# Second cross attention of a Perceiver: scores and weighing by halves of the keys, context turned over six steps

## The chip, the cores and the metric

One core of a Trainium2 chip. The metric is device time in microseconds (us) of one launch, the median of several runs. Engines are called as in the profile: PE (TensorE matmuls), PEld (its weight loads), DVE (VectorE), ACT (ScalarE), POOL (GpSimd), SP (SyncE, which here issues DMAs).

## The reference, cut to what matters

A Perceiver of two layers: cross attention, self attention and experts, twice, each added to `x` (8 x 64 x 256). The change lies in the second layer's cross attention over a context of 8 batches x 1601 keys x 192 values, with 16 heads of 64:

```python
def _L1_xattn_ref(x, context, g_x, b_x, g_c, b_c, Wq, Wk, Wv, Wo):
    xn, cn = layer_norm(x, g_x, b_x), layer_norm(context, g_c, b_c)
    q, k, v = ((a @ W).reshape(B, -1, H, DH).transpose(0, 2, 1, 3)
               for a, W in ((xn, Wq), (cn, Wk), (cn, Wv)))
    attn = softmax(einsum('bhid,bhjd->bhij', q, k) / sqrt(DH))
    out = einsum('bhij,bhjd->bhid', attn, v)
    return out.transpose(0, 2, 1, 3).reshape(B, N, H * DH) @ Wo
```

## The kernel before, in words

`stage_l1_cross` folds the key weights into the queries, so that scores are taken against the normalised context itself, and weighs the context itself, so that the value weights `Wv` and then `Wo` are applied at the end. It has three blocks: one that makes the folded queries (`qAh`, `qAl`, `qSB` and the 64-row `q5`, all fp16), the loop, and an end.

**The loop** (L2787 to L2949) has 64 steps: 8 batches of 8 groups of 128 query rows. A step `t` works on 1601 keys in two halves: half 0 is 8 tiles of 128 keys, half 1 is 5 tiles, 577 keys, of which the last tile has 65. The context of a batch stands in two slots: `c16` (keys on partitions, high and low fp16 parts, read by the weighing) and `ct`, its transpose (read by the scores).

- PE, `score(t, h)` (L2826): five passes of query parts, each with two matmuls: 512 and 512 keys in half 0, 512 and 65 in half 1. The passes with `q5` use 64 rows. It waits until an older score's bank has been read (`exped`), and at the first step of a batch until the last tiles of that half are turned into `ct` (`turned_tile`): tiles 6 and 7 for half 0, 11 and 12 for half 1.
- PE, `weigh(t)` (L2843): 13 tiles x 3 matmuls (L2852, L2854, L2855) of 193 or 192 columns, half 0 then half 1. Each half waits until its transposed exponentials have landed (`e_turned`).
- PE's order: `score(t, 0)`, `score(t, 1)`, `weigh(t - 2)`, per step.
- DVE: maximum of each half (L2907), the shift (L2911, needs both), the low fp16 half of the exponentials (L2916). Between the shift and the low half of half 0 it does the tile work of the next batch's context: statistics (L2616, L2618) and splitting (L2922, L2923).
- ACT: exponentials of both halves, twice each (L2892 fp32, L2893 fp16), the scaled output of three steps earlier (L2871, L2872), and the normalising of the next batch's tiles (L2881, L2882).
- POOL: the reciprocal root for those tiles (L2628 to L2635).
- SP, one queue, in program order: `turn_exps(t, h)` (L2803) transposes both fp16 parts of a half's exponentials by DMA (16 blocks of 128x128 for half 0, 10 for half 1); `turn_tile` (L2680) transposes one tile of the next batch's context (three blocks), at most two in flight; `load_context` (L275) loads the raw context of the batch after next in two parts, behind tiles 6 and 12.

Which tile is worked on in which step of a batch is set by `coming_tiles` (L2792), with the 13 tiles spread over five steps: `later=0` (statistics and root) in steps 0 to 4, `later=2` (normalise, split, turn) in steps 2 to 6, as 3, 3, 2, 3, 2 tiles. The last batch has none. SP's order in a step:

```python
if t:
    turn_exps(t - 1, 1)
for m in coming_tiles(t, 2):
    turn_tile(sp, j, m)
    if j + 1 < B and m in (SPLIT - 1, KT - 1):
        load_context(sp, j + 1, 0 if m < KT - 1 else 1)
turn_exps(t, 0)
```

**The end** (L2951 on): SP first loads `wvA`, two halves of `wvB` and `wo` (together 2 MiB), then the next stage's weights. PE turns the outputs in jobs (L2994), applies `Wv` (`values`, L3008 and L3012, waiting for `wv_loaded`) and `Wo` (L3021).

Of the kernel before, what the change touches and what calls it, by code (L numbers as in the profile page):

```python
# [10 lines left out]
F32 = mybir.dt.float32  # L11
F16 = mybir.dt.float16
# [5 lines left out]
P = 128  # L18
B, N, D = 8, 64, 256
# [3 lines left out]
M, CD = 1601, 192  # L23
KT = -(-M // P)
MP = KT * P
TAIL = M - (KT - 1) * P
CB = CD - P
# [45 lines left out]
class Core:  # L73
# [23 lines left out]
    def sem(self, name):  # L97
        self.sems.append(self.nc.alloc_semaphore(name=name))
        return self.sems[-1]
# [154 lines left out]
class L1CrossWeights:  # L254
# [18 lines left out]
    def load_context(self, sp, j, part):  # L273
        tiles = slice(0, self.SPLIT) if part == 0 else slice(self.SPLIT, KT)
        sp.dma_start(self.raw[:, tiles, :], self.core.dram["c_ctx"][j, :, :].rearrange("(n p) k -> p n k", p=P)[:, tiles, :])\  # L275
            .then_inc(self.raw_loaded[part], 16)
# [2279 lines left out]
def stage_l1_cross(core, ready, coming, after):  # L2556
# [10 lines left out]
    nc, d = core.nc, core.dram  # L2567
    DH = 64
    W = H * DH
    PR = H // 2  # L2570
    HN = H * N
    G = HN // P
    VW = CD + 1
    SCALE = float(DH) ** -0.5
    halves = [slice(0, N), slice(N, P)]
# [7 lines left out]
    STEPS = B * G  # L2583
    HALF = [range(0, 8), range(8, KT)]
# [4 lines left out]
    ONE = 15  # L2589
    HI = ONE + 1  # L2590
    LO = ONE + VW

    with ExitStack() as ctx:
        sb = lambda name, shape, dt=F32, to=ctx: to.enter_context(nc.sbuf_tensor(f"l1x_{name}", shape, dt))
        sem = lambda name: core.sem(f"l1x_{name}")

        aA, aB = sb("aA", [P, B, G, P]), sb("aB", [P, B, G, CB])
        gcol, bcol, gscale = sb("gcol", [P, 2]), sb("bcol", [P, 2]), sb("gscale", [P, 2])
        lctx = ctx.enter_context(ExitStack())
        lsb = lambda name, shape, dt=F32: sb(name, shape, dt, lctx)  # L2600
        qAh, qAl = lsb("qAh", [P, B, HN], F16), lsb("qAl", [P, B, HN], F16)
        qSB = lsb("qSB", [P, B, HN], F16)
        q5 = lsb("q5", [DH, B, HN], F16)
        w_loaded = sem("w_loaded")
# [35 lines left out]
        gscaled = sem("gscaled")  # L2640


        c16 = lsb("c16", [P, 2, KT, LO + CB + CD], F16)
        ch, cl = c16[:, :, :, 0:LO + CB], c16[:, :, :, LO + CB:LO + CB + CD]
        ct = ready.ct

# [7 lines left out]
        eT = [ready.spare, lsb("eT", [P, 2 * KT, P], F16)]  # L2654
# [9 lines left out]
        shifted, weighed, rdenned, out_taken = sem("shifted"), sem("weighed"), sem("rdenned"), sem("out_taken")  # L2664

        e_turned = [[sem(f"e_turned{h}{k}") for k in range(2)] for h in range(2)]
# [9 lines left out]
        def turn_tile(sp, j, m):  # L2676
            nth = j * KT + m
            turned_tile(sp, nth - 2)
            sp.wait_ge(c_lo.sem, c_lo.at(j, m))
            sp.dma_start(ct[:, j % 2, m, :].rearrange("p (c k) -> p c k", k=P), c16[:, j % 2, m, HI:HI + 3 * P],  # L2680
                         transpose=True).then_inc(turned[nth % 2], 16)
# [5 lines left out]
        with ExitStack() as pctx, nc.Block() as block:  # L2687
# [6 lines left out]
            @block.sync  # L2694
            def _(sp):
                for columns, name in ((gcol, "L1_xattn_g_c"), (bcol, "L1_xattn_b_c")):
                    values = d[name].rearrange("(k o) -> k o", o=1)
                    sp.dma_start(columns[:, 0:1], values[0:P, :]).then_inc(w_loaded, 16)
                    for half in halves:
                        sp.dma_start(columns[half, 1:2], values[P:CD, :]).then_inc(w_loaded, 16)  # L2700

                sp.wait_ge(q_done, PR)
                for m in range(KT):
                    turn_tile(sp, 0, m)
                    if m in (SPLIT - 1, KT - 1):
                        load_context(sp, 1, 0 if m < KT - 1 else 1)
# [81 lines left out]
        with ExitStack() as pctx, nc.Block() as block:  # L2788
            bank = lambda what, n: pctx.enter_context(nc.psum_tensor(f"l1x_{what}_loop", [P, n, 512], F32))
            psS, psO = bank("psS", 6), bank("psO", 2)  # L2790

            coming_tiles = lambda t, later: [m for m in range(KT) if m * 5 // KT == t % G - later] if t < STEPS - G else []  # L2792
            block_of = lambda m, lo: m + 8 * lo if m < 8 else 16 + m - 8 + (KT - 8) * lo
            scores_of = lambda u: psS[:, u % 3 * 2:u % 3 * 2 + 2, :].rearrange("p c n -> p (c n)")[:, 0:KEYS[u % 2]]

            @block.sync
            def _(sp):
                def turn_exps(t, h):
                    first, blocks = 16 * h, ROOM[h] // P * 2
                    sp.wait_ge(e_split, 2 * t + h + 1)  # L2800
                    if t >= 2:
                        sp.wait_ge(weighed, t - 1)
                    sp.dma_start(eT[t % 2][:, first:first + blocks, :],  # L2803
                                 e16[h][t % 2][:, :, :].rearrange("p a n -> p (a n)"),
                                 transpose=True).then_inc(e_turned[h][t % 2], 16)

                for t in range(STEPS):
                    j = t // G + 1
                    if t:
                        turn_exps(t - 1, 1)  # L2810
                    for m in coming_tiles(t, 2):
                        turn_tile(sp, j, m)
                        if j + 1 < B and m in (SPLIT - 1, KT - 1):
                            load_context(sp, j + 1, 0 if m < KT - 1 else 1)
                    turn_exps(t, 0)
                turn_exps(STEPS - 1, 1)

            @block.gpsimd
# [5 lines left out]
            @block.tensor  # L2824
            def _(pe):
                def score(t, h):  # L2826
                    u, b, cols = 2 * t + h, t // G, slice(t % G * P, (t % G + 1) * P)
                    if t % G == 0:
                        for m in (HALF[h][-2], HALF[h][-1]):
                            turned_tile(pe, b * KT + m)  # L2830
                    if u >= 3:
                        pe.wait_ge(exped, u - 2)
                    passes = ((qAh, 0, P), (qAh, 2 * P, P), (qAl, 0, P), (qSB, P, P), (q5, P, DH))
                    for i, (q, x, rows) in enumerate(passes):
                        for c in range(2):
                            ms = HALF[h][4 * c:4 * c + 4]
                            keys = P if ms[-1] < KT - 1 else TAIL
                            ins = pe.matmul(psS[:, u % 3 * 2 + c, 0:len(ms) * keys].rearrange("p (n k) -> p n k", k=keys),  # L2838
                                            q[0:rows, b, cols], ct[0:rows, b % 2, ms[0]:ms[-1] + 1, x:x + keys],
                                            start=(i == 0), stop=(i == len(passes) - 1))  # L2840
                    ins.then_inc(scored, 1)

                def weigh(t):  # L2843
                    s, ps = t // G % 2, psO[:, t % 2, :]
                    if t >= 2:
                        pe.wait_ge(out_taken, t - 1)
                    for h in range(2):
                        pe.wait_ge(e_turned[h][t % 2], 16 * (t // 2 + 1))
                        for m in HALF[h]:
                            keys = P if m < KT - 1 else TAIL  # L2850
                            hi, lo = [eT[t % 2][0:keys, block_of(m, k), :] for k in range(2)]
                            pe.matmul(ps[:, 0:VW], hi, ch[0:keys, s, m, ONE:LO], start=(m == 0), stop=False,  # L2852
                                      skip_group_check=True)
                            pe.matmul(ps[:, 1:VW], hi, cl[0:keys, s, m, :], start=False, stop=False, skip_group_check=True)  # L2854
                            ins = pe.matmul(ps[:, 0:VW], lo, ch[0:keys, s, m, ONE:LO], start=False, stop=(m == KT - 1),  # L2855
                                            skip_group_check=True)
                    ins.then_inc(weighed, 1)

                for t in range(STEPS + 2):
                    if t < STEPS:  # L2860
                        score(t, 0)
                        score(t, 1)
                    if t >= 2:
                        weigh(t - 2)

            @block.scalar
            def _(act):
# [81 lines left out]
                        lo_half(t, 0)  # L2949

        lctx.close()  # L2951
        wo, wvA, wvB = sb("wo", [P, PR, D]), sb("wvA", [P, W]), sb("wvB", [P, W])
        aTA, aTB = sb("aTA", [P, 2, 2, B, N]), sb("aTB", [P, 2, 2, B, N])
        outT = sb("outT", [P, PR, TOK])
        wv_loaded, wo_loaded = sem("wv_loaded"), sem("wo_loaded")


        JOBS = [(kind, g) for p in range(G // 2) for kind, g in (("A", 2 * p), ("B", 2 * p), ("A", 2 * p + 1))]
# [4 lines left out]
        with ExitStack() as pctx, nc.Block() as block:  # L2963
# [3 lines left out]

            @block.sync
            def _(sp):
                sp.dma_start(wvA[:, :], d["L1_xattn_Wv"][0:P, :]).then_inc(wv_loaded, 16)  # L2970
                for half in halves:
                    sp.dma_start(wvB[half, :], d["L1_xattn_Wv"][P:CD, :]).then_inc(wv_loaded, 16)
                sp.dma_start(wo[:, :, :], d["L1_xattn_Wo"].rearrange("(c p) n -> p c n", p=P)).then_inc(wo_loaded, 16)
                coming.load(sp)

            @block.gpsimd
# [255 lines left out]
```

## Time and profile before

| | us |
|---|---|
| median of 3 runs | 1493.2 (1490.7 to 1496.46) |
| the profiled execution's own time | 1495.99 |
| its span | 1494.1 |
| loop of the second cross attention, in the span | about 621 to 1119 |

The time of the profiled execution is 1.9 us above its span. Times in the trace are counted from the start of the span. Matmuls are pipelined and their ends are modelled, so the start of one to the start of the next is read, not a duration. A wait for several semaphores is put down to the one that came last.

### The profile page before, as it was taken

What the parts mean: (1) busy time and instruction counts of PE and PEld (TensorE: products, weight loads), DVE (VectorE), ACT (ScalarE), POOL (GpSimd) and SP (SyncE); (2) the same over time, 40 slices, a digit from 0 to 9 for tenths busy, and PEclk for the clock granted to TensorE, in tenths of its full rate; (3) what the DMA queues carried; (4) which work ended last, traced back from release to release, by engine and by line L of the source; (5) the groups of instructions that cost most, each with busy time, mean ns of one, the idle gap of its engine ahead of it and who ended that gap; (6) DMA issues with size and microseconds to landing.
All of it is one profiled execution on the core that took longest, in us unless ns stands there. A gap on an engine that the chain in (4) does not pass through costs nothing. (4 is left out here: it accounts for less than half of the span.)

```text
span 1494.1 us, 37281 instructions
## 1 busy us (share of the span) xinstructions
PE 1309.9 (88%) x14952; PEld 951.5 (64%) x14952; DVE 955.5 (64%) x2183; ACT 810.1 (54%) x1343; POOL 324.3 (22%) x566
## 2 busy tenths in 40 slices
PE   6999999978877887899998988989988889956798
PEld 4787878854654774365666665656664447746697
DVE  6566766644667755876776767757542256668864
ACT  5776666734336523685775856758542144434422
POOL 3223232212321001143251432514000131110000
PEclk9999999998998999999999999999998899988999
DMA  5112412001125420377879777886865110305300
GB/s 142 54 54 62 155 45 57 7 4 34 29 100 164 140 92 6 80 146 145 164 137 175 140 144 164 138 164 130 143 115 169 42 29 15 114 29 201 125 2 16
DMA packets 316038, 144.68 MB, mean 97 GB/s; under 512 B 269544, under 2 KB 297516, under 8 KB 315868
## 3 DMA queue, kind: packets, MB, share of 16 engines
q1 hardware_dynamic: 315868, 142.30, 41.2%
q8 instruction: 121, 1.98, 0.6%
q14 instruction: 49, 0.40, 0.1%
HBM read 71.86 MB, written 0.52 MB: 48 GB/s over the span
## 5 line engine op out<-in xcount | busy, mean ns | idle before, releaser
L2907 DVE TENSOR_REDUCE l1x_tops<-l1x_psS_loop 128x1 f32<-128x1024 f32 (+1 forms) x128 | 126.4, 987 | 67.0 <-PE l1x_psS_loop L2838 66.1
L2892 ACT ACTIVATE y<-l1x_psS_loop,l1x_minus_top 128x1024 f32<-128x1024 f32 x64 | 71.3, 1114 | 136.9 <-DVE l1x_minus_top L2911 103.2
L2852 PE MATMUL l1x_psO_loop<-l1x_c,region 128*128 128x193 f16 (+1 forms) x416 | 107.6, 259 | 19.5 <-DMA region<-l1x_e 19.5
L2916 DVE TENSOR_TENSOR l1x_e<-y,l1x_e 128x1024 f16<-128x1024 f32 x64 | 78.3, 1223 | 62.7 <-ACT l1x_e L2893 62.7
L716 ACT ACTIVATE l0x_e<-l0x_psS,l0x_rn 128x1024 f32<-128x1024 f32 x104 | 110.7, 1111 | 11.8 <-PE l0x_psS L579 9.5
L2838 PE MATMUL l1x_psS_loop<-region,l1x_qAh 128*128 128x512 f16 (+1 forms) x512 | 109.5, 336 | 5.2 <-ACT l1x_e L2893 3.2
L2852 PE MATMUL l1x_psO_loop<-l1x_c,l1x_eT 128*128 128x193 f16 (+1 forms) x416 | 103.4, 249 | 9.6 <-DMA l1x_eT<-l1x_e 9.6
L2855 PE MATMUL l1x_psO_loop<-l1x_c,region 128*128 128x193 f16 (+1 forms) x416 | 107.3, 258 | 0.0
L2854 PE MATMUL l1x_psO_loop<-l1x_c,region 128*128 128x192 f16 (+1 forms) x416 | 107.3, 258 | 0.0
L2855 PE MATMUL l1x_psO_loop<-l1x_c,l1x_eT 128*128 128x193 f16 (+1 forms) x416 | 103.2, 248 | 0.0
L2854 PE MATMUL l1x_psO_loop<-l1x_c,l1x_eT 128*128 128x192 f16 (+1 forms) x416 | 102.9, 247 | 0.0
L2628 POOL TENSOR_SCALAR l1x_minus_mean<-l1x_aggr 128x1 f32<-128x1 f32 x91 | 41.2, 453 | 268.8 <-DVE l1x_aggr L2618 263.8
L491 POOL TENSOR_TENSOR l0x_rn<-l0x_kss,minus_half 128x2 f32<-128x2 f32 x52 | 45.8, 881 | 212.2 <-DVE l0x_kss L773 212.2
L704 ACT ACTIVATE l0x_ksq<-l0x_psP 128x256 f32<-128x256 f32 x104 | 39.9, 383 | 83.7 <-PE l0x_psP L552 82.8
L579 PE MATMUL l0x_psS<-l0x_qb,l0x_kh 64*128 64x256 f16 x832 | 77.1, 270 | 0.0
L2838 PEld LDWEIGHTS l1x_psS_loop<-region,l1x_qAh 128*128 128x128 f16 x512 | 39.5, 98 | 57.4 <-issue 30.3
L2893 ACT ACTIVATE l1x_e<-l1x_psS_loop,l1x_minus_top 128x1024 f16<-128x1024 f32 x64 | 70.8, 1107 | 0.0
L2631 POOL TENSOR_TENSOR l1x_rstd<-l1x_rstd,minus_half 128x1 f32<-128x1 f32 x91 | 64.8, 712 | 7.6
L2838 PE MATMUL l1x_psS_loop<-region,l1x_q 64*128 64x512 f16 (+1 forms) x256 | 65.9, 338 | 0.0
L2838 PE MATMUL l1x_psS_loop<-region,l1x_qSB 128*128 128x512 f16 (+1 forms) x256 | 65.0, 336 | 0.0
L2838 PE MATMUL l1x_psS_loop<-region,l1x_qAl 128*128 128x512 f16 (+1 forms) x256 | 64.7, 335 | 0.0
L2852 PEld LDWEIGHTS l1x_psO_loop<-l1x_c,region 128*128 128x128 f16 (+1 forms) x416 | 42.9, 103 | 28.0 <-issue 27.6
(492 smaller groups left out, 4035.5 us busy)
## 6 DMA issues: line engine op xcount, KB each, us to landing
region<-in_c_l_experts SPq DMA_DIRECT2D x32, 512.0 KB, 4.6
region<-in_c_l_experts SPq DMA_DIRECT2D x36, 384.0 KB, 4.6
region<-in_c_ctx SPq DMA_DIRECT2D x8, 672.0 KB, 4.9
l0x_cA<-in_c_ctxT SPq DMA_DIRECT2D x24, 192.0 KB, 2.5
l0x_cB<-in_c_ctxT SPq DMA_DIRECT2D x48, 96.0 KB, 2.5
region<-in_c_ctx SPq DMA_DIRECT2D x8, 576.0 KB, 4.7
l0x_cA<-in_c_ctxT SPq DMA_DIRECT2D x8, 256.0 KB, 3.0
l0x_cB<-in_c_ctxT SPq DMA_DIRECT2D x16, 128.0 KB, 3.4
```

The lines of the kernel that those rows point to most:

```text
L491: pool.tensor_tensor(rn[:, at], kss[:, at], core.minus_half[:, 0:2], ALU.pow).then_inc(rnorms, 1)
L579: ins = pe.matmul(psS[:, g % 2, a, c * HQ * N:(c + 1) * HQ * N], k[part, g % 4, cols], qb[part, g // KT, q, c, :, :].rearrange("p h q -> p ...
L716: act.activation(e32[:, g % 4, :], psS[:, g % 2, :, :].rearrange("p a n -> p (a n)"), ACT.Exp, scale=rn[:, g % 4:g % 4 + 1]).then_inc(expe ...
L2631: pool.tensor_tensor(rstd[:, m:m + 1], rstd[:, m:m + 1], core.minus_half[:, 0:1], ALU.pow)\
L2838: ins = pe.matmul(psS[:, u % 3 * 2 + c, 0:len(ms) * keys].rearrange("p (n k) -> p n k", k=keys), q[0:rows, b, cols], ct[0:rows, b % 2, ms[ ...
L2852: pe.matmul(ps[:, 0:VW], hi, ch[0:keys, s, m, ONE:LO], start=(m == 0), stop=False, skip_group_check=True)
L2854: pe.matmul(ps[:, 1:VW], hi, cl[0:keys, s, m, :], start=False, stop=False, skip_group_check=True)
L2855: ins = pe.matmul(ps[:, 0:VW], lo, ch[0:keys, s, m, ONE:LO], start=False, stop=(m == KT - 1), skip_group_check=True)
L2892: act.activation(e32[h][:, 0:KEYS[h]], ps, ACT.Exp, bias=bias)
L2893: act.activation(e16[h][t % 2][:, 0, 0:KEYS[h]], ps, ACT.Exp, bias=bias).then_inc(exped, 1)
L2907: dve.tensor_reduce(tops[:, t % 2, h:h + 1], scores_of(2 * t + h), AX.X, ALU.max).then_inc(topped, 1)
L2916: dve.tensor_tensor(e16[h][t % 2][:, 1, 0:KEYS[h]], e32[h][:, 0:KEYS[h]], e16[h][t % 2][:, 0, 0:KEYS[h]], ALU.subtract).then_inc(e_split, 1)
```

## The change

- PE's order becomes `score(t, 0)`, `weigh(t - 2, 0)`, `score(t, 1)`, `weigh(t - 2, 1)`.
- In half 1 each pass takes the matmul of 65 keys ahead of that of 512.
- The 13 tiles are spread over six steps: `later=0` in steps 0 to 5, `later=2` in steps 2 to 7, as 3, 2, 2, 2, 2, 2 tiles.
- SP issues `turn_exps(t, 0)` ahead of a step's tiles.
- `wvA`, `wvB` and `wo` are loaded in the loop, behind `turn_exps(58, 0)` and a wait for 56 weighings, into room that is no longer used (the context slot of batch 6, and queries of batches 0 to 3); `qAh` and `c16` live on until the end for that.

```diff
-            coming_tiles = lambda t, later: [m for m in range(KT) if m * 5 // KT == t % G - later] if t < STEPS - G else []
+            coming_tiles = lambda t, later: [m for m in range(KT) if m * 6 // KT == t % G - later] if t < STEPS - G else []
...
                     if t:
                         turn_exps(t - 1, 1)
+                    turn_exps(t, 0)
                     for m in coming_tiles(t, 2):
                         turn_tile(sp, j, m)
                         if j + 1 < B and m in (SPLIT - 1, KT - 1):
                             load_context(sp, j + 1, 0 if m < KT - 1 else 1)
-                    turn_exps(t, 0)
+                    if t == STEPS - G + 2:
+
+                        sp.wait_ge(weighed, STEPS - G)
+                        sp.dma_start(wvA, d["L1_xattn_Wv"][0:P, :]).then_inc(wv_loaded, 16)
+                        for half in halves:
+                            sp.dma_start(wvB[half, :], d["L1_xattn_Wv"][P:CD, :]).then_inc(wv_loaded, 16)
+                        sp.dma_start(wo, d["L1_xattn_Wo"].rearrange("(c p) n -> p c n", p=P)).then_inc(wo_loaded, 16)
...
-                        for c in range(2):
+                        for c in (0, 1) if h == 0 else (1, 0):
...
+                for t in range(STEPS + 2):
                     for h in range(2):
...
-                for t in range(STEPS + 2):
-                    if t < STEPS:
-                        score(t, 0)
-                        score(t, 1)
-                    if t >= 2:
-                        weigh(t - 2)
+                        if t < STEPS:
+                            score(t, h)
+                        if t >= 2:
+                            weigh(t - 2, h)
```

`weigh(t, h)` is the body of the old `weigh(t)` for one half; it signals `weighed` behind half 1 alone.

## Rows read from the trace of the kernel before

**Rows 1.** Waits in the loop, 640 to 1105 us: total, times, longest (us).
```profile
ACT y L2892 <- DVE l1x_minus_top L2911: 92.0, 53, 4.3
...
PE l1x_psO_loop L2852 <- DMA region<-l1x_e: 19.5, 11, 2.9
...
PE l1x_psO_loop L2852 <- DMA l1x_eT<-l1x_e: 7.0, 8, 2.2
```
**Rows 2.** Timeline of PE: starts of four steps (start us, us, engine, line, operation).
```profile
642.16 1.03 PE L2838 MATMUL l1x_psS_loop<-region,l1x_qAh 128*128 128x512 f16 x4
...
828.30 1.03 PE L2838 MATMUL l1x_psS_loop<-region,l1x_qAh 128*128 128x512 f16 x4
...
835.38 1.03 PE L2838 MATMUL l1x_psS_loop<-region,l1x_qAh 128*128 128x512 f16 x4
...
1102.40 1.03 PE L2838 MATMUL l1x_psS_loop<-region,l1x_qAh 128*128 128x512 f16 x4
```
**Rows 3.** Stretches: length; busy PE, PEld, DVE, ACT, POOL; PEclk; DMA share; GB/s.
```profile
686.20:691.10 4.90, 4.89 (x39) 4.66 (x40) 1.82 (x4) 3.37 (x4) 3.80 (x12) 0.65 1.09 206
694.90:698.20 3.30, 3.30 (x42) 3.29 (x41) 2.76 (x9) 1.77 (x2) 0.85 (x3) 1.00 0.60 71
...
1128.80:1138.90 10.10, 10.10 (x32) 4.31 (x32) 1.53 (x2) 2.05 (x3) 0.00 (x0) 0.56 1.04 407
```
**Rows 4.** Timelines of DVE and SP in one step that turns tiles.
```profile
781.86 1.23 DVE L2916 TENSOR_TENSOR l1x_e<-y,l1x_e 128x1024 f16<-128x1024 f32 x1 [0.22 <-ACT l1x_e L2893]
...
787.73 3.67 SPq L2803 DMA_TRANSPOSE region<-l1x_e  x1
```
**Rows 5.** Timeline of PE inside the step that starts at 828.30 us.
```profile
830.65 0.67 PE L2838 MATMUL l1x_psS_loop<-region,l1x_qAh 128*128 128x512 f16 x4
...
831.40 0.41 PE L2838 MATMUL l1x_psS_loop<-region,l1x_qSB 128*128 128x512 f16 x2
831.75 0.42 PE L2838 MATMUL l1x_psS_loop<-region,l1x_q 64*128 64x512 f16 x2
832.09 0.26 PE L2852 MATMUL l1x_psO_loop<-l1x_c,l1x_eT 128*128 128x193 f16 x1
```
**Rows 6.** Timeline of DVE and ACT: a step's softmax; the last step's exponentials.
```profile
801.76 0.75 DVE L2907 TENSOR_REDUCE l1x_tops<-l1x_psS_loop 128x1 f32<-128x577 f32 x1
...
802.80 1.11 ACT L2892 ACTIVATE y<-l1x_psS_loop,l1x_minus_top 128x1024 f32<-128x1024 f32 x1 [4.33 <-DVE l1x_minus_top L2911]
...
804.95 1.23 DVE L2916 TENSOR_TENSOR l1x_e<-y,l1x_e 128x1024 f16<-128x1024 f32 x1 [2.19 <-ACT l1x_e L2893]
...
1107.71 1.11 ACT L2892 ACTIVATE y<-l1x_psS_loop,l1x_minus_top 128x1024 f32<-128x1024 f32 x1 [3.02 <-DVE l1x_minus_top L2911]
```
**Rows 7.** DMA issues in the loop, and one at the end: median us to landing.
```profile
region<-in_c_ctx SPq DMA_DIRECT2D x6, 672.0 KB, 4.9
...
region<-l1x_c SPq DMA_TRANSPOSE x91, 2.4
...
region<-region SPq DMA_TRANSPOSE x30, 3.5
l1x_eT<-l1x_e SPq DMA_TRANSPOSE x30, 4.4
...
l1x_wo<-in_L_xattn_Wo SPq DMA_DIRECT2D x1, 1024.0 KB, 8.2
```
**Rows 8.** Timeline of SP: three tiles, then a half 0.
```profile
835.87 3.93 SPq L2680 DMA_TRANSPOSE region<-l1x_c  x3
839.90 1.85 SPq L2803 DMA_TRANSPOSE l1x_eT<-l1x_e  x1
```
**Rows 9.** Timeline of SP and PE at the start of the end block.
```profile
1120.11 0.35 SPq L2970 DMA_DIRECT2D l1x_wvA<-in_L_xattn_Wv  x1
...
1123.33 0.59 SPq L2973 DMA_DIRECT2D l1x_wo<-in_L_xattn_Wo  x1
...
1128.77 1.97 PE L3008 MATMUL l1x_psV_end<-l1x_aTA,l1x_wvA 128*64 128x512 f32 x4 [4.92 <-DMA l1x_wvB<-in_L_xattn_Wv]
```

More of the change, by code:

```diff
@@ L2598, in stage_l1_cross @@
         gcol, bcol, gscale = sb("gcol", [P, 2]), sb("bcol", [P, 2]), sb("gscale", [P, 2])
+        qAh, c16 = sb("qAh", [P, B, HN], F16), sb("c16", [P, 2, KT, 2 * CD + CB + 16], F16)
+        free = c16[:, B % 2, :, :].rearrange("p n k -> p (n k)").bitcast(F32)
+        wvA, wvB = free[:, 0:W], free[:, W:2 * W]
+        wo = qAh[:, 0:4, :].rearrange("p b n -> p (b n)").bitcast(F32).rearrange("p (c n) -> p c n", n=D)
+        wv_loaded, wo_loaded = sem("wv_loaded"), sem("wo_loaded")
         lctx = ctx.enter_context(ExitStack())
         lsb = lambda name, shape, dt=F32: sb(name, shape, dt, lctx)
-        qAh, qAl = lsb("qAh", [P, B, HN], F16), lsb("qAl", [P, B, HN], F16)
+        qAl = lsb("qAl", [P, B, HN], F16)
         qSB = lsb("qSB", [P, B, HN], F16)
@@ L2640, in stage_l1_cross @@
         gscaled = sem("gscaled")
-        c16 = lsb("c16", [P, 2, KT, LO + CB + CD], F16)
         ch, cl = c16[:, :, :, 0:LO + CB], c16[:, :, :, LO + CB:LO + CB + CD]
@@ L2841, in score, with weigh @@
                     ins.then_inc(scored, 1)
-                def weigh(t):
+                def weigh(t, h):
                     s, ps = t // G % 2, psO[:, t % 2, :]
-                    if t >= 2:
+                    if t >= 2 and h == 0:
                         pe.wait_ge(out_taken, t - 1)
-                    for h in range(2):
[L2848 to L2857, printed above, removed]
@@ L2859, in _ @@
-                for t in range(STEPS + 2):
-                    if t < STEPS:
-                        score(t, 0)
-                        score(t, 1)
-                    if t >= 2:
-                        weigh(t - 2)
+                    pe.wait_ge(e_turned[h][t % 2], 16 * (t // 2 + 1))
+                    for m in HALF[h]:
+                        keys = P if m < KT - 1 else TAIL
+                        hi, lo = [eT[t % 2][0:keys, block_of(m, k), :] for k in range(2)]
+                        pe.matmul(ps[:, 0:VW], hi, ch[0:keys, s, m, ONE:LO], start=(m == 0), stop=False,
+                                  skip_group_check=True)
+                        pe.matmul(ps[:, 1:VW], hi, cl[0:keys, s, m, :], start=False, stop=False, skip_group_check=True)
+                        ins = pe.matmul(ps[:, 0:VW], lo, ch[0:keys, s, m, ONE:LO], start=False, stop=(m == KT - 1),
+                                        skip_group_check=True)
@@ L2866, in _ @@
+                    if h == 1:
+                        ins.then_inc(weighed, 1)
+                for t in range(STEPS + 2):
+                    for h in range(2):
+                        if t < STEPS:
+                            score(t, h)
+                        if t >= 2:
+                            weigh(t - 2, h)
             @block.scalar
@@ L2951, in stage_l1_cross @@
         lctx.close()
-        wo, wvA, wvB = sb("wo", [P, PR, D]), sb("wvA", [P, W]), sb("wvB", [P, W])
         aTA, aTB = sb("aTA", [P, 2, 2, B, N]), sb("aTB", [P, 2, 2, B, N])
         outT = sb("outT", [P, PR, TOK])
-        wv_loaded, wo_loaded = sem("wv_loaded"), sem("wo_loaded")
         JOBS = [(kind, g) for p in range(G // 2) for kind, g in (("A", 2 * p), ("B", 2 * p), ("A", 2 * p + 1))]
@@ L2969, in _ @@
             def _(sp):
[L2970 to L2973, printed above, removed]
                 coming.load(sp)
```

## The prediction

> **What bounds the kernel now.** The change lies in the loop of the second cross attention, from about 621 to 1119 us, and at the head of the block behind it. I read the waits of TensorE first: in the loop it idles only ahead of the weighing, for 19.5 + 7.0 = 26.5 us in 19 waits of up to 2.9 us, all for a transposed half 0 of the exponentials [rows 1]. Then its timeline, for the period: a step without a wait takes 835.38 - 828.30 = 7.08 us, yet the 60 steps from 642.16 to 1102.40 take 460.2 us against 60 x 7.08 = 424.8 [rows 2]. The excess is 35.4 us. The rest of it, 8.9 us, is the clock: behind a long wait the weighing runs at a granted 0.65 of full speed and takes 4.9 us instead of 3.3 [rows 3]; four more weighings look the same.
>
> So the loop is bound by TensorE, apart from some 5 us per batch. Why these waits? SP is one queue. In a step that brings tiles of the next batch, the low half of half 0 was ready at 781.86 + 1.23 = 783.1, but its transpose was issued only at 787.73, behind tiles and a context load [rows 4].
>
> **The change, part by part.** I lay one step out, with 0 at the start of its score of half 0, called S0; W0 and W1 are the halves of the weighing of two steps earlier. S0 takes 830.65 - 828.30 = 2.35, S1 832.09 - 830.65 = 1.44, and the weighing 835.38 - 832.09 = 3.29 us [rows 2, 5], of which W0 is 24 of 39 matmuls, 2.02, and W1 1.27.
>
> *Order on TensorE.* S0, W0, S1, W1 holds the same matmuls and as many waits, so the period stays 7.08: gain nothing by itself. S1 ends at 5.81 instead of 3.79, W0 is due at 2.35 instead of 3.79, W1 as before at 5.81. The room of the softmax between S1 and W0 shrinks by 2.02 + 1.44 = 3.5 us.
>
> *Short matmul first.* A pass of half 1 takes 0.25 us (831.40 - 830.65 over three passes), and only passes into and out of the 64-row query part q pay 0.1 more: 831.75 - 831.40 = 0.35, 832.09 - 831.75 = 0.34 [rows 5]. The short one hides no weight load and uncovers none; the new order has the same four changes of row count per step. I take 0; both ends are in the rivals.
>
> *Exponentials ahead of tiles.* From the start of the maximum of S1 it is 1.04 to the exponentials and 3.19 to the start of the low half, which takes 1.23 [rows 6]. With the maximum at 5.9 the exponentials start at 6.9 and the low half is done at 10.3. ACT had room, it waited for the shift in 53 steps, 92.0 us in all [rows 1]; on DVE no step has three tiles both in the statistics and in the split any more. Were either late, 1.7 us of room follow below. SP is free at 10.3; a half 0 lands 4.4 after its issue [rows 7], at 14.7 to 14.8, and W0 is due at 14.16 + 2.35 = 16.5. So in steps with one period these waits go: **-35.4 us**. What is late next is what SP now issues behind it.
>
> *Half 1 and the loads behind the tiles.* Half 0 holds SP 1.9, each tile 4.03 / 3 = 1.34 [rows 8]. With two tiles SP comes to half 1 (ready at 12.4) at 14.9; it lands 3.5 later at 18.4, and W1 is due at 14.16 + 5.81 = 20.0: hidden. With three tiles (seven times) it lands at 20.1: **+0.7** in all. With a context load behind the tiles (six batches, fifth step) the load is issued at 14.9 and lands at 19.8 [rows 7]; half 1, ten blocks at (4.4 - 2.4) / 13 = 0.15 each, follows at 21.2. That is 1.2 us late, six times: **+7.2** (0 to 12). Behind the second load of each batch the gap of the next part covers it. The loads themselves leave some 7 us later; the first is read from the next batch's first step on, the second in its fourth, both over two steps later.
>
> *Six steps instead of five.* This decides. Tiles 11 and 12 are now turned in the last step of the batch, behind that step's half 0 on SP, and S1 of the next batch's first step reads them. From the end of S1 in the last step it is 0.1 to the maximum, 3.19 + 1.23 = 4.42 from there to the end of the low half, 1.9 for half 0's issue, 1.34 for tile 11's, and 2.4 until tile 12, issued next, has landed [rows 6 to 8]. That is 10.1 us. TensorE has W1, the next S0 and W0 meanwhile, 1.27 + 2.35 + 2.02 = 5.64. It stands 4.45 us, with W1 and all later scores queued behind; ACT and DVE run dry. Seven boundaries: 31.2. A wait of this length should drop the clock to 1.2 GHz as the long ones of rows 3 did, 1.6 each, 11.2 (0 to 23). Together **+42.4** (28, with waits of 4 us and no fall, to 58, with 5 us and two falls each). The tile work of ACT, DVE and POOL spreads over six steps likewise and ends no wait by itself.
>
> *The end's weights earlier.* SP's new wait, weighings of 56 steps, is met a step earlier. But four transfers, 2 MiB, now lie ahead of half 1 of step 58. In the block behind the loop the same four landed 1123.33 + 8.2 - 1120.11 = 11.4 us after the first was issued [rows 7, 9]. Issued at 12.3 they end at 23.7, half 1 at 25.2, due 20.0: 5.2 late, and 1.6 of clock: **+6.8** (0, if the transposes pass the transfers, to 9, with two falls of the clock); I take the row, as it shows these very transfers on this queue. By the Trainium skill's page "DMA: Bandwidth & Descriptors", section "Anatomy of one DMA — SWDGE (gpsimd) path", a transfer takes some 2.0 us and then its bytes at 436 GB/s, which I estimate at 6.8 us for the 2 MiB. By that half 1 would be 0.6 us late, without a fall of the clock, and the whole sum 6.2 us lower; the 11.4 us of the trace don't agree. At the other end TensorE no longer waits 4.92 us for wvB, and the 10.1 us behind it, granted 0.56, would take some 4.1 less [rows 3, 9]: **-9** (-4.9 to -9.3). The next stage's weights start 3.9 us earlier; they were early already.
>
> *Tail and head.* In the last step nothing covers the softmax: its exponentials started 1107.71 - 1102.40 = 5.31 after S0 [rows 2, 6], now at 6.9, so the last weighing is 1.6 later, behind a wait of some 3.9 us that should cost clock too: **+3.3** (1.5 to 4). At the head W0 of the first step fits ahead of a score that waits for ACT: 0 (-1 to 1). Buffers that now outlive the loop cost no time: the same sizes, no copy.
>
> **Sum:** -35.4 + 0.7 + 7.2 + 42.4 + 6.8 - 9 + 3.3 = +16. Against the profiled execution's 1496.0 us that is 1512; that execution lies 2.8 above the runs' median of 1493.2, so I forecast **1509 us**.
>
> **The rivals.** *The clock stays up.* If the boundary waits leave 2.4 GHz granted, 9 x 1.6 = 14 us fall away, for 1495 us: no change. For: of 19 waits only five were followed by slow weighings [rows 1, 3]. Against: these five stood behind five of the six longest, all under 2.9 us, and the new ones are longer. Chance 0.22.
>
> *Weight loads vanish (faster).* If the new order hid the four exposed loads of q, 4 x 0.1 x 64 = 25.6 us would go: 1484 us. Three of the four end the slowdown (16 - 19 = -3), all four are needed to pass 0.5%. For: the other passes show no such delay, and how loads are pulled ahead is seen here in one order alone. Against: the delay stands at the changes between 128 and 64 rows, and the new order keeps each of them [rows 5]. Chance 0.16.
>
> *It doesn't do what it says.* The order of SP changes, but half 0 stays late, because SP is still held by the loads and tiles of the step before: if half of the 35.4 us stays, 1527 us. For: an issue after a load held SP 3.67 us [rows 4]. Against: two tiles and two halves at 1.9 hold SP for 2.7 + 3.8 = 6.5 of 7.08 us. Chance 0.10.
>
> **How the numbers follow.** A difference under 0.5%, 7.5 us, is about what a measurement of this kernel can't tell from none. My forecast has 0.52 and with the third rival makes slower 0.62; the clock rival is the same, 0.22; faster has 0.16. The range reaches from the middle of the faster case, 1484, to the edge of the third, 1526; outside lie about half of each of these and the far ends of the boundary term, some 0.17. The slower cases alone span 1501 to 1526.
>
> **What would show it.** Right: no wait ahead of W0 inside a batch; seven waits ahead of S1 of some 4.5 us, released by a transpose of c16 into ct; behind them a granted clock near 0.65; one wait of W1 of about 5 us near step 60; the first matmul with wvA right after the third transpose job; steps of 7.08 elsewhere. Wrong: S1 of a batch's first step without a wait (then the sum is about -26), a step other than 7.08, or waits for half 0 as before. A time under 1486 refutes the boundary term or the constant period.

## The result, and the profile after

The changed kernel takes 1548.6 us (median of 4 runs, 1547.23 to 1552.31) against 1494.5 for the kernel before on the same chip: ratio 1.037, 95% interval 1.034 to 1.040. It is slower, as forecast, but by 54 us where the sum gave 16, and outside the range. The profiled executions, 1547.23 and 1495.99 us, differ by 51.2.

The waits in the changed kernel's loop, 640 to 1125 us, answer to [rows 1] (us in total, times, longest; L2852 scores, L2865 weighing). Behind L2865, `region<-region` and `l1x_eT<-yT` are half 1 of the exponentials, `region<-l1x_e` and `l1x_eT<-l1x_e` half 0:

```profile
ACT y L2906 <- DVE l1x_minus_top L2925: 171.9, 56, 10.2
...
PE l1x_psS_loop L2852 <- issue: 34.2, 7, 5.2
...
PE l1x_psO_loop L2865 <- DMA region<-region: 22.9, 13, 3.4
...
PE l1x_psO_loop L2865 <- DMA l1x_eT<-yT: 2.7, 3, 1.1
...
PE l1x_psO_loop L2865 <- DMA l1x_eT<-l1x_e: 0.8, 1, 0.8
...
PE l1x_psO_loop L2865 <- DMA region<-l1x_e: 0.2, 1, 0.2
```

ACT waits longer for the shift than before (171.9 us for 92.0, the first row), so it is not what binds, and the half-0 waits, 26.5 us before, are down to 1.0. In their place stand seven gaps ahead of a score, and 25.6 us of waits for half 1, to which one more of 4.65 behind the end's weights comes below. A step without a wait still takes 7.08 us, from 772.52 to 779.60 on PE's timeline:

```profile
772.52 0.60 PE L2852 MATMUL l1x_psS_loop<-region,l1x_qAh 128*128 128x512 f16 x2
...
779.60 0.60 PE L2852 MATMUL l1x_psS_loop<-region,l1x_qAh 128*128 128x512 f16 x2
...
760.22 1.12 PE L2852 MATMUL l1x_psS_loop<-region,l1x_qAh 128*128 128x65 f16 x4 [5.18 <-issue]
...
1143.13 0.35 PE L2865 MATMUL l1x_psO_loop<-l1x_c,region 128*128 128x193 f16 x1 [4.65 <-DMA region<-region]
...
1185.37 1.08 PE L3016 MATMUL l1x_psV_end<-l1x_aTA,l1x_c 128*64 128x512 f32 x4
```

The third row is one of the seven gaps: half 1 of a batch's first score, its short matmul first, after 5.18 us. The profile names no releaser; tiles 11 and 12 had been issued at 756.49 and 757.79, behind a half 0, and the second landed 2.3 us later, at 760.1; at all seven boundaries this score starts 0.1 us behind the landing of tile 12. The last row is the end block's first `values`, which no longer waits [rows 9]. What the clock did behind such waits (PEclk is the granted share: 0.50 is the lower of TensorE's two levels, 1.2 GHz; columns as in [rows 3]):

```profile
760.20:762.80 2.60, 2.58 (x10) 0.87 (x10) 0.00 (x0) 0.00 (x0) 0.00 (x0) 0.50 0.82 200
762.80:766.10 3.30, 3.30 (x20) 2.60 (x20) 2.28 (x8) 2.11 (x3) 1.04 (x4) 0.57 0.55 121
741.70:745.60 3.90, 3.90 (x12) 1.17 (x9) 0.17 (x1) 2.31 (x6) 0.00 (x0) 0.56 0.75 142
...
1187.30:1195.30 8.00, 8.00 (x48) 4.78 (x48) 3.75 (x5) 2.04 (x3) 0.00 (x0) 1.00 0.82 329
```

The first two lie behind the boundary's gap, the third behind a half-1 wait of 2.75 us, the last in the end block, which was granted 0.56 before. Why half 1 is late stands in SP's timeline of one step with a context load, started at 715.63:

```profile
725.32 1.36 SPq L2809 DMA_TRANSPOSE l1x_eT<-yT  x1
726.77 2.24 SPq L2809 DMA_TRANSPOSE region<-l1x_e  x1
729.10 3.87 SPq L2686 DMA_TRANSPOSE region<-l1x_c  x2
733.03 0.57 SPq L275 DMA_DIRECT2D region<-in_c_ctx  x1
733.69 2.66 SPq L2809 DMA_TRANSPOSE region<-region  x1
```

Half 0 is issued 11.1 us into the step (laid out: 10.3), since SP still issues the half 1 before it. Two tiles behind it hold SP 3.87 us (2.8 to 3.0 in the other five steps with a first load; laid out: 2.68, [rows 8], from tiles behind tiles), and the load leaves at 17.4, not 14.9. Half 1 behind it landed 5.6 us after its issue, at 23.6 of the step, and W1 waited 2.75 us. Over the six such steps half 0 left at 11.4 on average, the load at 17.0 (16.0 to 17.5), and half 1 landed at 22.1 to 25.2, where 21.2 was laid out.

The difference by the terms of the prediction, in the profiled executions (waits from PE's timeline by step; clock is the time by which matmuls behind a wait took longer than in a step without one):

| term | forecast | measured |
|---|---|---|
| half-0 waits and their clock | -35.4 | -34.6 (26.5 and 9.1 of before, 1.0 left) |
| half 1 behind tiles and loads | +7.9 | +36.3 (25.6 of waits, 10.7 of clock) |
| boundary | +42.4 | +49.7 (34.2 and 15.5) |
| end's weights: in the loop; end block | +6.8; -9 | +7.0 (4.65 and 2.3); -9.4 (59.24 to 49.82 us) |
| tail; head and start of the loop | +3.3; 0 | +3.1; -0.6 |

With -0.8 behind the block that is 50.7 of the 51.2 us. Of the 25.6 us, 15.7 lie two steps behind a batch's first load (six times, 1.6 to 3.4 us), 6.2 two steps behind three tiles (six times, 0.4 to 1.5).

### The profile page after: what moved, and what is told of

It reads as the page before. It is cut to its first block and busy times, and to the rows that moved or that the text cites. A ratio compares the mean times of both kernels' runs of the same rounds, so it can differ in the third digit from the quotient of the medians.

```text
span 1545.4 us, 37281 instructions
## 1 busy us (share of the span) xinstructions
PE 1325.2 (86%) x14952; PEld 954.9 (62%) x14952; DVE 956.6 (62%) x2183; ACT 810.3 (52%) x1343; POOL 343.1 (22%) x566
## 5 line engine op out<-in xcount | busy, mean ns | idle before, releaser
L2852 PE MATMUL l1x_psS_loop<-region,l1x_qAh 128*128 128x512 f16 (+1 forms) x512 | 116.6, 352 | 37.0 <-issue 34.2
L2865 PE MATMUL l1x_psO_loop<-l1x_c,region 128*128 128x193 f16 (+1 forms) x416 | 109.3, 263 | 30.0 <-DMA region<-region 27.5
L2635 POOL TENSOR_SCALAR l1x_minus_mean<-l1x_aggr 128x1 f32<-128x1 f32 x91 | 57.0, 627 | 304.1 <-DVE l1x_aggr L2625 299.7
L716 ACT ACTIVATE l0x_e<-l0x_psS,l0x_rn 128x1024 f32<-128x1024 f32 x104 | 110.7, 1112 | 11.8 <-PE l0x_psS L579 9.5
L2865 PE MATMUL l1x_psO_loop<-l1x_c,l1x_eT 128*128 128x193 f16 (+1 forms) x416 | 104.5, 251 | 7.3 <-DMA l1x_eT<-l1x_e 4.6
L2868 PE MATMUL l1x_psO_loop<-l1x_c,region 128*128 128x193 f16 (+1 forms) x416 | 108.9, 262 | 0.0
L2852 PEld LDWEIGHTS l1x_psS_loop<-region,l1x_qAh 128*128 128x128 f16 x512 | 45.4, 102 | 67.1 <-issue 44.8
L2865 PEld LDWEIGHTS l1x_psO_loop<-l1x_c,region 128*128 128x128 f16 (+1 forms) x416 | 43.1, 104 | 53.8 <-DMA region<-region 32.1
L2852 PE MATMUL l1x_psS_loop<-region,l1x_qAl 128*128 128x512 f16 (+1 forms) x256 | 68.5, 351 | 0.0
L2852 PE MATMUL l1x_psS_loop<-region,l1x_qSB 128*128 128x512 f16 (+1 forms) x256 | 67.4, 346 | 0.0
L2852 PE MATMUL l1x_psS_loop<-region,l1x_q 64*128 64x512 f16 (+1 forms) x256 | 67.0, 343 | 0.0
L2865 PEld LDWEIGHTS l1x_psO_loop<-l1x_c,l1x_eT 128*128 128x128 f16 (+1 forms) x416 | 41.3, 99 | 28.5 <-issue 22.3
```

Of the source, the lines that this page charges most:

```text
L716: act.activation(e32[:, g % 4, :], psS[:, g % 2, :, :].rearrange("p a n -> p (a n)"), ACT.Exp, scale=rn[:, g % 4:g % 4 + 1]).then_inc(expe ...
L2635: pool.tensor_scalar(minus_mean[:, m:m + 1], aggr[:, m, 0:1], -1.0, None, ALU.mult).then_inc(meaned.sem, 1)
```

## The experiments

Theory 1 was that the loss is the order of SP's queue; the main rival (theory 2) that it is TensorE's alternating order. Medians are followed by the ratio to the kernel before with its 95% interval; differences to the changed kernel are between medians.

**e1, the last step's tiles ahead of half 0.** In the changed kernel:

```diff
+                    last = t % G == G - 1
                     if t:
                         turn_exps(t - 1, 1)
+                    if last: tiles()
                     turn_exps(t, 0)
-                    for m in coming_tiles(t, 2):
...
+                    if not last: tiles()
```

> The changed kernel with one edit: in the last step of each batch alone, the two tiles and the load of the context are issued ahead of half 0 of the exps, as before the change; in every other step half 0 stays first. Theory 1 (the order of SP's queue: tiles 11 and 12 land after the next batch's first score wants them, and the clock falls behind that wait): the seven gaps ahead of the first score of a batch (34.2 us together, some 15 us of half clock behind them) go, a half-0 wait of about 2 us comes back at each of the seven steps after a boundary's eve: 45 us less to 30 us less, 1505 to 1520 us. Theory 2 (the alternating order of the score and weighing matmuls leaves the softmax too little room; the boundary only shows it): the gaps move to the waits of the weighing and no more than 10 us is gained, 1539 us or more. Theory 3 (the 2 MiB of weights in the loop and the falls of the clock that it brings): no change, 1545 us or more.

Measured: 1513.2 us (1.0126, 1.0091 to 1.0161), 35.4 less than the changed kernel. The boundary's gaps fell from 34.2 to 10.6 us, the clock behind them from 15.5 to 3.5; half 1's waits stayed (27.7 against 30.2). Of the half-0 waits expected back behind a boundary's eve, some 2 us each, 2.9 us came in all. So the boundary is the larger half of the loss, in the size of theory 1.

**e2, the old order on TensorE.**

```diff
-                    for h in range(2):
-                        if t < STEPS: score(t, h)
-                        if t >= 2: weigh(t - 2, h)
+                    if t < STEPS: score(t, 0); score(t, 1)
+                    if t >= 2: weigh(t - 2, 0); weigh(t - 2, 1)
```

> The changed kernel with the order of TensorE's matmuls alone put back: both scores of a step, then both halves of the weighing. Theory 1: the boundary's gaps stay at 4.5 to 5.2 us each (the first score of a batch stands at the head of the step in both orders); half 1 of the exps comes about 1.7 us sooner (its scores end sooner, by a half of the weighing) and is wanted at the same time, but its issue still stands behind tiles, so the half-1 waits (some 26 us, half clock behind them some 11) shrink by a half at most: 1528 to 1549 us. Theory 2 (the alternating order is the loss): 1500 us or less.

Measured: 1532.9 us (1.0260, 1.0231 to 1.0289), 15.7 less. The waits (PE in the loop, the two main rows):

```profile
PE l1x_psS_loop L2852 <- issue: 44.4, 7, 7.1
PE l1x_psO_loop L2865 <- DMA region<-region: 10.2, 7, 2.7
```

Half 1's waits are halved (11.7 us with a row of 1.5 not shown, for 25.6), but the boundary's gaps grew by 10 us, against theory 1's "stay": in this order S1 comes 2 us sooner behind the last step, ahead of W0. The alternating order gives at the boundary and takes inside the batch.

**e3, tiles ahead of half 0 in every step.** In the changed kernel:

```diff
-                    turn_exps(t, 0)
                     for m in coming_tiles(t, 2):
                         turn_tile(sp, j, m)
...
+                    turn_exps(t, 0)
```

> The changed kernel with SP's order alone put back: tiles and loads ahead of half 0 of the exps in each step. Theory 1: the boundary's gaps (34.2 us and 15 us of half clock) and the half-1 waits (26 us and 11 us) go; the half-0 waits of before (some 20 us, 35 with the half clock) come back: 1490 to 1510 us. Theory 2 (alternating order): the half-0 waits come back while the half-1 waits stay, 1545 us or more.

Measured: 1502.2 us (1.0065, 1.0044 to 1.0087), 46.4 less: 3.4 us at the boundary, one half-1 wait of 4.4 (behind the end's weights), 23.5 us of half-0 waits. As theory 1 has it, but the wait of before is back.

**e4, the end's weights alone**, in the kernel before (the change's hunks on `wo`, `wvA`, `wvB` and the step that loads them).

```diff
+                    if t == STEPS - G + 2:
+                        sp.wait_ge(weighed, STEPS - G)
+                        sp.dma_start(wvA, ...)
...
```

> The kernel before with one part of the change alone: the end's weights are fetched in step 58 of the loop (into memory that is free by then), all else as before. Theory 1: the end block gets 9 us shorter; the half 1 that stands behind the 2 MiB waits 4 to 5 us in step 60 and the clock falls for some 2 us: 1490 to 1494 us, 1 to 4 us under the kernel before. Theory 3 (the weights' traffic and its clock are the loss): 1500 us or more.

Measured: 1490.7 us (0.9979, 0.9957 to 1.0001). One wait of 2.7 us behind the 2 MiB (4 to 5 expected), 1.6 of clock. The median is 2.7 us lower, and the interval just takes in no change: this part is not the loss.

**e5, the loads issued by ScalarE**, one step later, in the changed kernel.

```diff
                 for t in range(STEPS + 3):
...
+                    for m in coming_tiles(t - 1, 2) if t else []:
...
+                            act.wait_ge(c_lo.sem, c_lo.at(j, m))
+                            load_context(act, j + 1, 0 if m < KT - 1 else 1)
```

> The changed kernel with one edit: the two loads of the next context in each batch are issued by ScalarE, one step later, and no longer by SP. Theory 1 in its finer form (what is issued by SP lands in the order of issue, so a half 1 behind a load waits until the load has landed, 4 to 5 us): the waits of the weighing two steps after the first load (16.7 us and some 9 us of half clock behind them) fall to those of a step without a load, 1525 to 1540 us, and a half 1 behind the load's old place lands 3.5 us after its issue in place of 6. Theory 4 (the load and the transposes share the DMA engines whichever queue they come from): the waits stay, 1544 us or more.

Measured: 1556.8 us (1.0444, 1.0404 to 1.0483), 8 us more. The half-1 waits of the seventh step are gone (16.7 to 1.3 us), but 12.9 us stand in the sixth, where the first load now runs, and the boundary's gaps grew from 34.2 to 45.3: the second load is now issued within 0.5 us of the last step's half 0, which then holds SP 3.9 to 5.0 us ahead of tiles 11 and 12. The issues around one load (SP's timeline and ACT's):

```profile
728.67 1.45 SPq L2809 DMA_TRANSPOSE l1x_eT<-yT  x1
729.03 0.38 ACTq L275 DMA_DIRECT2D region<-in_c_ctx  x1
730.21 4.34 SPq L2809 DMA_TRANSPOSE region<-l1x_e  x1
```

And the landings of that stretch:

```profile
region<-in_c_ctx ACTq DMA_DIRECT2D x1, 672.0 KB, 5.3
...
l1x_eT<-yT SPq DMA_TRANSPOSE x1, 5.9
```

A half 1 issued 0.36 us ahead of a load on another queue lands 0.2 us after it, 5.9 us after its issue; in the changed kernel the median of that pair is 4.0. In five of the six batches the half 1 ahead of the first load took 5.9 to 7.2 us to land, in the sixth 4.9. The queue wasn't the cause, the load's traffic was: the finer form of theory 1 fell, theory 4 holds. The Trainium skill's page "DMA: Bandwidth & Descriptors", section "Issuing engines are not separate DMA queues", says that transfers of SP, ACT and POOL interleave on the same 16 engines, and that issuing from several saves only issue time; this row agrees.

**e6, half 0 first, alone**, in the kernel before (five steps, so no tile in a batch's last step).

```diff
                     if t:
                         turn_exps(t - 1, 1)
+                    turn_exps(t, 0)
                     for m in coming_tiles(t, 2):
...
-                    turn_exps(t, 0)
```

> The kernel before with one part of the change alone: half 0 of the exps ahead of the tiles and loads on SP; the context is still turned over five steps, so no tile is issued in the last step of a batch. Theory 1: the half-0 waits (26.5 us and 9 us of half clock) go but for 2 us, no gap at the boundary, and half 1 now stands behind three tiles in three steps of each batch (some 0.5 us of wait each) and behind a load in two (1.4 to 2.4 us each): seven times 4 to 6 us come back, some of it with half clock: 1485 to 1502 us, about the time of before. If the order of the queue costs nothing by itself and all of the loss is the boundary: 1465 to 1475 us.

Measured: 1501.1 us (1.0061, 1.0033 to 1.0089). No half-0 wait inside a batch is left, and 26.3 us of half-1 waits stand in their place (26.5 before), with 3.6 at the boundary: the wait changed its name.

**e7, the alternating order alone**, in the kernel before.

```diff
+                    for h in range(2):
+                        if t < STEPS: score(t, h)
+                        if t >= 2: weigh(t - 2, h)
```

> The kernel before with one part of the change alone: the scores and the weighing alternate by halves of the keys on TensorE; SP's order, five steps and the end's weights as before. Theory 1: the head step and the tail get 2 us shorter and longer, half 0 is wanted 1.7 us sooner after the scores than before so the half-0 waits grow by some of that where tiles stand ahead of it: 1493 to 1510 us. Theory 2 (the alternating order is the loss): 1520 us or more. If the alternating order frees the softmax: under 1485 us.

Measured: 1516.9 us (1.0178, 1.0138 to 1.0217), above theory 1's range, below its rival's. 44.5 us of half-0 waits in 32 steps (26.5 in 19 before): with half 0 behind tiles, the 3.5 us less room make 13 more steps wait and cost 18 us of waits in all.

**e8, half 0 first with the loads on ScalarE**: e6 and e5's edit together.

> Half 0 ahead of the tiles on SP, five steps, the old order on TensorE, the end's weights at the end as before, and the loads of the context issued by ScalarE one step later. Theory 1: no boundary gap, few half-0 waits, and only the half-1 waits behind three tiles are left (three a batch, 0.5 us each, some 10 us): 1468 to 1482 us, under the kernel before. Theory 4 (the loads hinder the transposes from any queue): 1485 to 1502 us, as with the loads on SP.

Measured: 1500.6 us (1.0049, 1.0028 to 1.0070), that of e6. Theory 4 again.

**e9, no loads of contexts 2 to 7**, in the changed kernel.

```diff
-                        if j + 1 < B and m in (SPLIT - 1, KT - 1):
-                            load_context(sp, j + 1, 0 if m < KT - 1 else 1)
...
-            dve.wait_ge(raw_loaded[m >= SPLIT], j * 16 + 16)
+            dve.wait_ge(raw_loaded[m >= SPLIT], min(j, 1) * 16 + 16)
```

> The changed kernel without the loads of contexts 2 to 7 (the loop's two loads a batch are left out, so batches 2 to 7 are normed again from what is left of context 1; the same instructions otherwise). Theory 4 (the load's bytes hinder the transposes whichever queue brings them): the half-1 waits two steps after the first load of a batch (16.7 us and some 9 us of half clock) go, those behind three tiles (11 us) and the gaps at the boundary stay: 1520 to 1532 us. If the transposes of the tiles alone hold half 1 up: 1540 us or more.

Measured: 1526.3 us (1.0213, 1.0195 to 1.0232), 22.3 less, in theory 4's band. PE's waits:

```profile
PE l1x_psS_loop L2850 <- issue: 34.6, 7, 5.6
PE l1x_psO_loop L2863 <- DMA region<-region: 13.0, 10, 4.1
PE l1x_psO_loop L2863 <- DMA l1x_eT<-yT: 3.1, 5, 1.0
```

The boundary's gaps are untouched; of half 1's 30.2 us of waits 14.1 go, and 8.5 of clock. So the loads' share of the half-1 term is 22 us, where the prediction had 7.2.

**e10, half 0 first and the loads in steps without tiles**: e6, e4, and

```diff
-                        if j + 1 < B and m in (SPLIT - 1, KT - 1):
...
+                    if t % G == G - 1 and j + 1 < B: load_context(sp, j + 1, 0)
+                    if t and t % G == 0 and j < B: load_context(sp, j, 1)
```

> Half 0 ahead of the tiles on SP, context turned over five steps, old order on TensorE, the end's weights in step 58, and the two loads of a batch moved to steps that turn no tile (the first behind half 0 of a batch's last step, the second behind half 0 of the next batch's first). Theory 4: a load in such a step delays a half 1 that has 3 to 4 us of room, so of the 26.3 us of half-1 waits with loads among the tiles some 15 us and 7 us of half clock go, and the weights take 3 us more: 1470 to 1485 us, under the kernel before. If tiles behind half 0 are the cost and not the loads: 1490 us or more.

Measured: 1496.7 us (1.0023, 1.0004 to 1.0043), a miss: the time is that of the rival, tiles behind half 0. 21.2 us of half-1 waits are left, nearly all behind three tiles, and 8.7 us ahead of the score in a batch's third step are new.

**e11, six steps alone**, in the kernel before.

```diff
-m * 5 // KT
+m * 6 // KT
```

> The kernel before with one part of the change alone: the context is turned over six steps in place of five, tiles and loads still ahead of half 0 on SP. Theory 1: tiles 11 and 12 are issued before half 0 of the last step, in time for the next batch but for a wait of at most 2 us, and half 0 waits behind tiles in one step more of each batch: 1486 to 1505 us. If turning tiles in the last step costs the boundary by itself: 1520 us or more.

Measured: 1503.5 us (1.0069, 1.0047 to 1.0091). The time is in the range, the reason isn't: 21.2 us of boundary gaps, where I expected 2 at most. In the batch's last step SP issues half 0 of the step before, half 1 of it, then tiles 11 and 12, and the score waits for tile 12 (SP's timeline, and the score on PE's):

```profile
738.33 1.93 SPq L2809 DMA_TRANSPOSE region<-l1x_e  x1
740.36 1.79 SPq L2809 DMA_TRANSPOSE region<-region  x1
742.23 2.66 SPq L2686 DMA_TRANSPOSE region<-l1x_c  x2
744.95 0.57 SPq L275 DMA_DIRECT2D region<-in_c_ctx  x1
```

```profile
746.09 0.65 PE L2845 MATMUL l1x_psS_loop<-region,l1x_qAh 128*128 128x512 f16 x4 [2.41 <-DMA region<-l1x_c]
```

So the sixth step is late by itself. Half 0 ahead of the tiles makes it later: in this same order on TensorE, e2 has 44.4 us of gaps there.

**e12, the short matmul first, alone**, in the kernel before.

```diff
-                        for c in range(2):
+                        for c in (0, 1) if h == 0 else (1, 0):
```

> The kernel before with one part of the change alone: in half 1 of the scores the 65-column matmul of each pass goes ahead of the 512-column one. As in the prediction: the four matmuls a step behind a change of 128 and 64 rows keep their 0.1 us, 1489 to 1498 us. If the order hides those weight loads: 1468 us; if it uncovers more of them (one a pass): 1520 us.

Measured: 1493.2 us (1.0000, 0.9983 to 1.0017). Nothing, as predicted.

**e13, loads in steps without tiles, tiles still ahead of half 0, and the end's weights spread**, in the kernel before: e10's lines on the loads, and

```diff
+                    if t == STEPS - G + 2: ... wvA
+                    if t == STEPS - G + 3: ... wvB
+                    if t in (STEPS - G + 4, STEPS - G + 5): ... wo[:, part, :]
```

> The kernel before with the two loads of a batch moved behind half 0 of steps that turn no tile (tiles stay ahead of half 0, five steps, old order on TensorE), and the end's weights fetched in the last batch, a quarter or half a mebibyte a step over four steps. If loads ahead of a wanted half are a loss of their own: of before's 26.5 us of half-0 waits the 13.3 in the first step of a batch and the 6.3 in its seventh lose some 12 us, with 5 us of half clock, and the end 9 us: 1465 to 1478 us. If the queue of transposes is full and the wait only moves: only the end's 9 us are gained, 1482 to 1490 us.

Measured: 1480.3 us (0.9911, 0.9885 to 0.9937), faster than both kernels, just above the first range and below its rival's. Half 0's waits fell to 11.8 us and the clock behind waits to 2.5 (9.1 before), but a wait of before is new (all engines, in the loop):

```profile
DVE l1x_stats L2623 <- DMA region<-in_c_ctx: 33.6, 6, 6.3
...
PE l1x_psS_loop L2857 <- ACT l1x_e L2913: 12.4, 6, 2.6
```

The first load, issued in the batch's last step, lands after DVE wants it for the next statistics. That the score's gap follows from this (the low halves queue behind the statistics, then ACT, then the score) is argued from these two rows; e16 tests it.

**e14, the end's weights spread, alone**, in the kernel before: e13's lines above.

> The kernel before with the end's weights alone fetched in the loop, half a mebibyte a step over four steps of the last batch in place of 2 MiB in one. The end gains 9 us as in the run with the weights in one step, and the 2.7 us of wait and 1.6 us of half clock that it cost there go: 1482 to 1488 us. If a transfer of half a mebibyte delays the half 1 behind it as much: 1488 us or more.

Measured: 1486.3 us (0.9965, 0.9941 to 0.9988), and no wait for half 1 in the loop. Of the 10.5 us that e13 gains, 4.6 are this; the rest is the loads' new place.

**e15, e1 and e2 together.**

> The changed kernel with both the old order on TensorE and, in the last step of a batch, the two tiles and the load ahead of half 0. If the two are separate losses (35.4 and 15.7 us, each alone): 1497 us. If they share a part (with six steps alone in the kernel before, the boundary still had 21 us of gaps and 9 us of half clock): 1503 to 1515 us.

Measured: 1510.5 us (1.0118, 1.0071 to 1.0165). Not additive: the boundary keeps 23.7 us of gaps and about 12 of clock, against 10.6 and 3.5 in e1. The alternating order, which costs inside the batch, had given S1 two more us at the boundary.

**e16, e13 with both loads one step earlier.**

```diff
+                    if t % G in (G - 2, G - 1) and j + 1 < B:
+                        load_context(sp, j + 1, t % G - (G - 2))
```

> As e13, with the two loads one step earlier each: behind half 0 of the seventh step of a batch (which still turns two tiles ahead of its half 0) and of its last step. If the wait in the third step is VectorE's wait for the late first load (33.6 us in six times): the 12.4 us go and nothing comes back, 1466 to 1476 us. If a load behind half 0 in a step that turns tiles delays half 1 or the next half 0 by as much: 1478 us or more.

Measured: 1481.1 us (0.9917, 0.9891 to 0.9943), no better than e13. The gaps of the third step are gone, as they should be if the late load made them, but 12.7 us of half-1 waits stand in the first, two steps behind the load, with 9.0 of clock.

## Why the prediction was wrong

The bottleneck, the period, the places of the new waits and the sign held; the size did not.

- **The step that failed: "Half 1 and the loads behind the tiles", +7.9 for a measured 36.3.** That is 28 of the 35 us missing: 8.5 more behind the loads, 5.5 more behind three tiles, 3.7 in other steps, and 10.7 of clock. The layout took a tile at 1.34 us of SP from a place where tiles stand behind tiles, and let half 0 start when its data is ready. In the six steps with a load half 0 left 1.1 us later than that, and its issue and the two tiles took 0.9 more, so the load left 2.1 us late. From there the layout held: half 1 landed 1.5 us behind the load on average (1.2 to 2.7), for 1.4. e9, without the loads, bears the size out: they cost 22 us with their clock, where the term had 7.2. Behind four of the six waits behind a load, all four of 2.6 us or more, the granted clock was 0.56 to 0.70 for some 3.8 us; the term had no clock at all.
- **The boundary** was right as a mechanism and 7 us small: gaps of 4.6 to 5.2 us for 4.45, and 15.5 us of clock for 11.2. From the end of S1 to the landing of tile 12 it took 10.6 to 11.5 us for the 10.1 laid out; half 0 was issued about on time, 4.6 to 4.8 us behind S1 for 4.5. The cause is six steps and half 0 ahead of the last tiles together: in the old order on TensorE the gaps are 21.2 us with the tiles first (e11) and 44.4 with half 0 first (e2), in the alternating order 10.6 (e1) and 34.2.
- **Order on TensorE at nothing:** the period is indeed the same, but alone the order costs 24 us (e7) and in the changed kernel 16 on balance (e2). The 3.5 us of room were worked out, but half 0 was to be safe by going first; the 2.0 us that every issue comes later then fell on half 1.
- **Short matmul first, the end's weights, tail:** as predicted (e12; e4; the table). The four transfers took 11.2 us from 1130.67 until `wo` had landed, 9.0 us after its issue at 1132.89, for the 11.4 taken. The estimate of 6.8 us rests on a fit that the Trainium skill's page "DMA: Bandwidth & Descriptors", section "Anatomy of one DMA — SWDGE (gpsimd) path", gives for transfers issued from GpSimd, and these four were issued by SP. By it half 1 would have been 0.6 us late; it was 4.65.

Two roundings in the layout matter little: 19.8 and ten blocks at 0.15 make 21.3, not 21.2 (0.6 us in all), and the boundary's path adds up to 10.16, not 10.1 (0.5 us).

The rows behind the point on the end's weights, SP's timeline and the landings of the same stretch:

```profile
1130.67 0.98 SPq L2825 DMA_DIRECT2D l1x_c<-in_L_xattn_Wv  x1
1131.70 1.14 SPq L2827 DMA_DIRECT2D l1x_c<-in_L_xattn_Wv  x2
1132.89 0.60 SPq L2828 DMA_DIRECT2D l1x_qAh<-in_L_xattn_Wo  x1
1133.58 5.86 SPq L2809 DMA_TRANSPOSE region<-region  x1
```

```profile
l1x_qAh<-in_L_xattn_Wo SPq DMA_DIRECT2D x1, 1024.0 KB, 9.0
...
region<-region SPq DMA_TRANSPOSE x1, 9.5
```

Of the rivals, "the clock stays up" is refuted by the granted 0.50 to 0.57, "weight loads vanish" by e12, and "half 0 stays late" by the 1.0 us left of its waits. What was missing among them is a case in which the transposes and loads of a step together leave no room, so that whichever goes last is late: e6, e10 and e16 each moved a wait and gained nothing by it. How much of the 1.2 to 2.0 us that a tile's issue takes behind that of a half 0 (median 1.55) is SP's and how much the DMA engines' stays open; no run moved the tiles to another queue.

## What to carry to other kernels

Before reordering a queue, add up what it carries in each step: where that fills the step, an order only chooses who waits, and a gain comes from moving traffic to steps that have room (e13, e14). Take an issue's price from a place with the same neighbour ahead of it, and give each long new wait its fall of the clock. A spread over more steps is paid at the edge where the next consumer stands, so check the deadline of the last item first.

## What the hardware showed beyond that

A load delays a transpose that was issued ahead of it on another engine's queue: 5.9 us to land for 4.0 (e5). The DMA issue of one tile holds SP 1.21 us behind another tile (median of the changed kernel's loop), but 1.55 behind a half 0; that of a half 1 holds it 1.36 us behind a tile, but 2.54 behind a load. Behind a half-1 wait of 2.75 us the granted clock was 0.56 for 3.9 us; the four such waits of 2.6 to 3.4 us each cost 1.7 to 2.8 us more than themselves.
